# Softplus logarithms in PSUM, scan end states kept by transfers, and a new placement of a section's pieces

## What was changed

ScalarE's logarithm of softplus goes into a shared PSUM bank in place of the tile `soft` (from section 1 on), and VectorE's `delta` reads it there; so each section but the first has four more users of the two shared banks ("ln"), and what waited for `delta` waits for the emptied bank. ScalarE's copies of the last columns are gone: the sync engine issues one transfer per state from `h` to `carry`, 128 partitions x 4 single numbers, in sections 0 to 2 and 4 to 6 (96 in all). The ring of scans `h` grows from 8 to 12 buffers (three states), the ring of `ch` shrinks from 6 pairs to 4. The tables of steps are rewritten; the one for the last section, with its changes of the same kind, is cut here.

```diff
@@ -41,8 +41,9 @@
 FT = 4
 RD, LEAD = 8, 6
-RH = 8
-RC = 6
+RH = 12
+RC = 4
+RK = 4
 RB = 2
 LAG = 6
 HALF_SEC = SEC // 2
@@ -52,28 +53,28 @@
 PLAN = {
-    "xi": [0, 0, 1, 2, 2, 2, 2, 3, 3, 3, 4, 4, 5, 5, 5, 5], "skip": [5, 6, 7, 8], "x1T": [6, 9],
-    "ygT": [10, 11, 12, 13], "conv": [13, 14, 15, 15, 17, 17, 19, 19, 20, 20, 21, 22, 23, 23, 23, 25], "rt": [26],
-    "out": [27, 28, 28, 28, 29, 29, 30, 30, 32, 32, 33, 33, 35, 35, 35, 35], "cnt": [32],
-    "xp": [34, 35, 37, 37, 37, 38, 38, 38], "xpT": [40],
-    "z": [44, 45, 45, 45, 46, 46, 48, 48, 48, 48, 49, 50, 53, 54, 54, 54], "dxT": [56, 57, 58, 58], "xnT": [61, 62],
-    "take_xnT": [0, 0], "halo": [1], "take_xi": [1, 3, 7, 9], "take_x1T": [11, 11], "take_ygT": [12, 12, 13, 14],
-    "rstd1": [19], "norm": [20, 21, 22, 24], "silu": [26], "gate_exps": [32], "take_xp": [40],
-    "abs": [46, 47, 47, 48], "soft": [47, 47, 47, 50], "take_xpT": [43], "rstd2": [39], "x1": [54, 54, 58, 58],
-    "take_dxT": [59, 59, 60, 60], "gate": [5, 6, 6, 6], "stats1": [11, 12, 12, 14],
-    "tap": [18, 18, 20, 20, 24, 24, 26, 26], "choose": [27, 28, 28, 29], "place": [33, 33],
-    "residual": [29, 31, 34, 36], "delta": [51, 51, 52, 53], "take_z": [47, 51, 53, 55], "shift1": [17],
-    "gate_inputs": [29], "gates": [34], "dispatch": [34, 36, 36, 40, 40, 43, 50, 50], "dx": [49, 50, 50, 52],
-    "shift2": [50], "input": [46, 48, 48, 48],
+    "xi": [0, 0, 1, 2, 2, 2, 2, 2, 3, 3, 4, 4, 5, 5, 5, 5], "skip": [5, 6, 7, 8], "x1T": [7, 9],
+    "ygT": [10, 11, 12, 13], "conv": [14, 14, 15, 15, 17, 17, 19, 19, 20, 20, 20, 22, 23, 23, 23, 25], "rt": [25],
+    "out": [27, 27, 28, 28, 28, 29, 30, 30, 32, 32, 33, 33, 35, 35, 35, 35], "cnt": [31],
+    "xp": [35, 36, 36, 38, 38, 39, 39, 39], "xpT": [41],
+    "z": [43, 43, 44, 44, 44, 44, 45, 45, 51, 51, 51, 51, 52, 52, 53, 53], "dxT": [55, 57, 58, 58], "xnT": [60, 61],
+    "take_xnT": [0, 0], "halo": [1], "take_xi": [1, 1, 7, 10], "take_x1T": [9, 12], "take_ygT": [12, 13, 13, 16],
+    "rstd1": [15], "norm": [21, 22, 23, 23], "silu": [26], "gate_exps": [32], "take_xp": [41],
+    "abs": [45, 47, 47, 47], "soft": [46, 47, 48, 49], "take_xpT": [43], "rstd2": [42], "x1": [55, 57, 57, 58],
+    "take_dxT": [59, 59, 60, 60], "gate": [5, 5, 6, 6], "stats1": [11, 11, 13, 14],
+    "tap": [16, 18, 20, 21, 24, 24, 25, 26], "choose": [28, 28, 28, 29], "place": [33, 34],
+    "residual": [31, 31, 34, 36], "delta": [49, 49, 50, 50], "take_z": [44, 45, 52, 54], "shift1": [15],
+    "gate_inputs": [29], "gates": [34], "dispatch": [34, 36, 36, 40, 40, 42, 50, 50], "dx": [47, 49, 50, 50],
+    "shift2": [42], "input": [45, 45, 46, 46],
 }
 LAST_PLAN = {
...
 }
...
@@ -111,6 +112,9 @@
             if f < NSEC:
                 order += [("xp", f) for j in due(c, k, "xp") if j == 2 * DG - 1]
                 order += [("xpT", f) for j in due(c, k, "xpT")]
+                for j in due(c, k, "soft"):
+                    order += [("ln", f, j - 1)] if j else []
+                    order += [("ln", f, j)] if j == DG - 1 else []
                 order += [("dxT", f, j) for j in due(c, k, "dxT")]
                 order += [("z", f, j // 4) for j in due(c, k, "z") if j % 4 == 3]
             if c + 2 < NSEC:
@@ -140,9 +144,19 @@
 UNIT = {name: n for n, name in enumerate(ORDER)}
+def fills(name):
+
+    return sum(1 for other in ORDER[:UNIT[name] + 1] if other[0] != "ln")
+
+
+def is_saved(n):
+
+    return (n // NST) % PERB != PERB - 1
+
+
 def saved(n):
-    return sum(1 for m in range(n + 1) if (m // NST) % PERB != PERB - 1)
+    return sum(1 for m in range(n % RK, n + 1, RK) if is_saved(m))
 SAVED = [saved(n) for n in range(NSEC * NST)]
@@ -347,7 +361,7 @@
         u_done = sem("u_done")
         decay_done = sem("decay_done")
         scans = sem("scans")
-        carry_done = sem("carry_done")
+        carry_done = [sem(f"carry_done_{s}") for s in range(RK)]
         ch_done = sem("ch_done")
         y_done = sem("y_done")
         gated = sem("gated")
@@ -420,7 +434,7 @@
             return emptied[UNIT[name] % 2]
         def wait_filled(eng, *name):
-            eng.wait_ge(filled, UNIT[name] + 1)
+            eng.wait_ge(filled, fills(name))
         def wait_emptied(eng, *name):
             eng.wait_ge(emptied[UNIT[name] % 2], UNIT[name] // 2 + 1)
@@ -467,6 +481,14 @@
                 store_c(f)
                 sp.wait_ge(dt_stored, 16 * f)
                 sp.dma_start(soft[:, DG - 1, 0:SEC], dt_rows[f, :].partition_broadcast(P)).then_inc(dt_in, 16)
+
+            def save_carry(n):
+
+                if is_saved(n):
+                    sp.wait_ge(scans, DG * (n + 1))
+                    first = DG * n % RH
+                    with nc.allow_non_contiguous_dma(reason="one number per scan"):
+                        sp.dma_start(carry[:, n % NST, :], h[:, first:first + DG, SEC - 1]).then_inc(carry_done[n % RK], 16)
             def load_x(s):
                 if s:
@@ -514,6 +536,8 @@
                     if c < LAST and 8 * j <= PLAN["take_xp"][0] < 8 * (j + 1):
                         wait_emptied(sp, "xp", f)
                         spread_dt(f)
+                    save_carry(NST * c + 2 * j)
+                    save_carry(NST * c + 2 * j + 1)
                     if 8 * c + RB + j < ALL // 8:
                         load_c(8 * c + RB + j)
                     if c == LAST and j == 0:
@@ -602,7 +626,10 @@
                 pool.tensor_scalar(shift2[:, :], shift2[:, :], -1.0, None, ALU.mult).then_inc(shift2_made, 1)
             def make_dx(f, g):
-                pool.wait_ge(delta_done, DG * f + g + 1)
+                if f:
+                    wait_emptied(pool, "ln", f, g)
+                else:
+                    pool.wait_ge(delta_done, g + 1)
                 pool.wait_ge(xc_done, DG * (f + 1))
                 pool.tensor_tensor(dx[:, g, 0:SEC], delta[:, f % 2, g, :], xc[:, g, :], ALU.mult)\
                     .then_inc(dx_done, 1)
@@ -774,8 +801,10 @@
         def _(act):
             def exp_decay(k):
                 c, n, g = k // STEPS, k // DG, k % DG
-                if k % STEPS < DG:
-                    act.wait_ge(delta_done, DG * c + g + 1)
+                if k % STEPS < DG and c:
+                    wait_emptied(act, "ln", c, g)
+                if k < DG:
+                    act.wait_ge(delta_done, g + 1)
                 least(act, scans, k - RD + 1)
                 act.activation(decay[:, k % RD, :], delta[:, c % 2, g, :], ACT.Exp,
                                scale=nega[:, n % NST, g:g + 1]).then_inc(decay_done, 1)
@@ -797,14 +826,6 @@
                 act.activation(uT[:, n % 2, i, :], source, ACT.Copy,
                                scale=bcT[:, c % 2, i, 1 + n % NST:2 + n % NST]).then_inc(uT_act, 1)
-            def save_carry(n):
-
-                if (n // NST) % PERB != PERB - 1:
-                    act.wait_ge(scans, DG * (n + 1))
-                    first = DG * n % RH
-                    act.activation(carry[:, n % NST, :], h[:, first:first + DG, SEC - 1], ACT.Copy)\
-                        .then_inc(carry_done, 1)
-
             def front_rstd(s):
                 act.wait_ge(mv1_done, QT * (s + 1))
                 act.activation(veps[:, :], mv[:, :, 1], ACT.Ln, bias=eps[:, 0:1]).then_inc(veps1_done, 1)
@@ -900,7 +921,11 @@
                     act.activation(soft[:, g, 0:SEC], soft[:, g, 0:SEC], ACT.Exp, scale=-1.0).then_inc(soft_exp, 1)
                 else:
                     act.wait_ge(soft_exp, DG * f + g + 1)
-                    act.activation(soft[:, g, 0:SEC], soft[:, g, 0:SEC], ACT.Ln, bias=1.0).then_inc(soft_ln, 1)
+                    result = soft[:, g, 0:SEC]
+                    if f:
+                        least(act, emptied_by("ln", f, g), UNIT["ln", f, g] // 2)
+                        result = bank_of("ln", f, g)
+                    act.activation(result, soft[:, g, 0:SEC], ACT.Ln, bias=1.0).then_inc(soft_ln, 1)
             def take_dxT(f, i):
                 wait_filled(act, "dxT", f, i)
@@ -977,8 +1002,6 @@
                         make_uT(n + 1, 2)
                     if n + 1 < NST * NSEC and k % DG == 2 and not pool_makes(n + 1):
                         make_uT(n + 1, QT - 1)
-                    if n and k % DG == 2:
-                        save_carry(n - 1)
                     if r >= 0:
                         for j in due(c, k, "take_x1T"):
                             take_x1T(r, j)
@@ -1430,8 +1453,8 @@
                 c, n, g = k // STEPS, k // DG, k % DG
                 dve.wait_ge(decay_done, k + 1)
                 dve.wait_ge(u_done, k + 1)
-                if g == 0 and n >= 2:
-                    least(dve, carry_done, SAVED[n - 2])
+                if g == 0 and n >= RH // DG:
+                    least(dve, carry_done[(n - RH // DG) % RK], 16 * SAVED[n - RH // DG])
                 if k % 2 == 0:
                     least(dve, ch_done, (k - RH) // 2 + 1)
                 start = carry[:, n % NST, g:g + 1] if c % PERB else 0.0
```

(18 more changed lines are left out.)

## What the kernel has to compute

```python
xp = einsum('bli,pi->blp', x, x_proj_w)            # x: convolved, SiLU
delta = softplus(xp[..., :1] * dt_w[:, 0] + dt_b)
Bp, Cp = xp[..., 1:DS + 1], xp[..., DS + 1:]
dA = exp(delta[..., None] * -exp(A_log))
dB = delta[..., None] * Bp[:, :, None, :] * x[..., None]
h = dA_t * h + dB_t                                # for every token, channel, state
y = einsum('bdn,bn->bd', h, C_t) + x * D_skip
```

## Where the time went without the edit

| | |
|---|---|
| time, median of 3 runs | 1293.32 us (1293.3 to 1296.0) |
| time of the profiled execution | 1296.53 us |
| its span | 1294.8 us |
| busy over the span: PE, DVE, ACT, POOL | 91%, 68%, 72%, 67% |
| ACT busy from 256 to 736 us (five windows of 96 us) | 88.50, 91.16, 88.63, 89.53, 91.38 us |
| PE busy in the same windows | 89.54, 85.13, 88.46, 86.47, 87.38 us |
| DVE busy in the same windows | 82.21, 83.83, 82.08, 80.06, 86.99 us |
| POOL busy in the same windows | 78.13, 80.26, 84.36, 82.85, 83.78 us |

### Its profile

One profiled execution on the slowest core, in us unless ns is written; L12 is line 12 of the kernel. 1 busy time (PEld: TensorE's weight loads), 2 busy tenths in 40 slices (PEclk: granted clock), 3 DMA queues, 4 the chain that ended last, 5 costly groups with the idle time before them and its releaser, 6 DMA issues.

```text
span 1294.8 us, 20372 instructions
## 1 busy us (share of the span) xinstructions
PE 1173.3 (91%) x7486; PEld 1008.2 (78%) x7486; DVE 874.7 (68%) x1252; ACT 936.8 (72%) x1599; POOL 865.1 (67%) x561
## 2 busy tenths in 40 slices
PE   8898898899979889997998999898879999999995
PEld 6777797788769778976987897788668777777774
DVE  4697888879888988987898888898861111111125
ACT  4899999999899989989898988998921111111115
POOL 1497877877897798889779978998953221211245
PEclk9998999899989999999999999898989999999998
DMA  3144120121212122111211201133302322333345
GB/s 87 51 125 131 40 76 33 43 88 44 65 43 91 41 67 82 50 51 43 82 39 67 69 33 37 48 115 111 111 25 82 69 54 85 94 102 102 93 123 199
DMA packets 62082, 96.89 MB, mean 75 GB/s; under 512 B 9591, under 2 KB 47628, under 8 KB 61854
## 3 DMA queue, kind: packets, MB, share of 16 engines
q1 hardware_dynamic: 51406, 79.13, 18.7%
q0 software_dynamic: 10032, 15.13, 5.2%
q10 hardware_dynamic: 544, 1.31, 0.3%
HBM read 73.47 MB, written 27.65 MB: 78 GB/s over the span
## 4 chain that ended last, share of the span: by engine, by line
PE 59%; ACT 19%; DVE 8%; POOL 7%; issue 5%; DMA 2%; POOLq 0%; DVEq 0%; ACTq 0%; SPq 0%
PE banks L1423 11%; PE banks L1412 11%; PE banks L1094 10%; PE banks L1105 8%; DVE h L1438 6%; ACT decay L780 6%; ACT uT L797 5%; PE banks L1138 5%; POOL ch L632 3%; PE banks L1208 3%; PE banks L1152 2%; PE banks L1117 2%; PE banks L1162 2%; POOL slot_rows L661 2%; PE banks L1184 2%
## 5 line engine op out<-in xcount | busy, mean ns | idle before, releaser
L632 POOL TENSOR_TENSOR ch<-h,c_bc 128x1024 f32<-128x1024 f32 x255 | 601.8, 2374 | 111.2 <-DVE h L1438 95.6
L1438 DVE TENSOR_TENSOR_SCAN h<-decay,carry,banks 128x512 f32<-128x512 f32 x384 | 474.3, 1265 | 73.0 <-PE banks L1094 47.8
L1094 PE MATMUL banks<-ident,uT 128*128 128x128 f32 x2048 | 330.4, 286 | 75.2 <-DVE h L1438 31.0
L780 ACT ACTIVATE decay<-delta,nega 128x512 f32<-128x512 f32 x512 | 359.6, 713 | 31.2 <-DVE h L1438 28.8
L1094 PEld LDWEIGHTS banks<-ident,uT 128*128 128x128 f32 x2048 | 249.3, 146 | 137.2 <-DVE h L1438 68.0
L1105 PE MATMUL banks<-ident,ch 128*128 128x128 f32 x2048 | 315.3, 281 | 1.7 <-POOL ch L632 1.6
L1105 PEld LDWEIGHTS banks<-ident,ch 128*128 128x128 f32 x2048 | 250.6, 146 | 2.4 <-POOL ch L632 2.4
L1066 ACT ACTIVATE hid<-banks,b_sb 128x640 f32<-128x640 f32 x64 | 50.8, 794 | 221.0 <-PE banks L1412 221.0
L726 POOL DMA_INDIRECT y_rows<-eo_w,gidx x35 | 54.3, 1550 | 202.2 <-DVE eo_w L1730 196.9
L1438 DVE TENSOR_TENSOR_SCAN h<-decay,banks 128x512 f32<-128x512 f32 x128 | 150.7, 1208 | 35.7 <-PE banks L1094 31.1
L797 ACT ACTIVATE uT<-dxT_odd,bcT 128x512 f32<-128x512 f32 x232 | 158.5, 710 | 0.0
(11 more groups left out here) (183 smaller groups left out, 1528.4 us busy)
## 6 DMA issues: line engine op xcount, KB each, us to landing
c_bc<-c_rows SPq DMA_DIRECT2D x64, 512.0 KB, 3.7
w_even<-in_w_dram SPq DMA_DIRECT2D x8, 1024.0 KB, 6.9
w_odd<-in_w_dram SPq DMA_DIRECT2D x8, 1024.0 KB, 7.5
slot_rows<-rows POOLq DMA_DIRECT2D x1, 5160.0 KB, 25.9
xg<-slot_rows SPq DMA_DIRECT2D x7, 645.0 KB, 4.3
x_in<-in_x_dram SPq DMA_DIRECT2D x8, 512.0 KB, 6.4
xb<-in_x_dram SPq DMA_DIRECT2D x8, 512.0 KB, 7.3
y_rows<-rows SPq DMA_DIRECT2D x8, 512.0 KB, 6.4
```

Source lines behind the costliest of these rows:

```text
L632: pool.tensor_tensor(ch[:, j % RC, :, :], h[:, k % RH:k % RH + 2, :], c_bc[:, q % RB, n % 2:n % 2 + 1, :].to_broadcast([P, 2, SEC]), ALU.m ...
L780: act.activation(decay[:, k % RD, :], delta[:, c % 2, g, :], ACT.Exp, scale=nega[:, n % NST, g:g + 1]).then_inc(decay_done, 1)
L1094: mm = pe.transpose(u_ps[k % 2][:, tcol(i)], uT[:, n % 2, i, g * P:(g + 1) * P], ident[:, :])
L1438: dve.tensor_tensor_scan(h[:, k % RH, :], decay[:, k % RD, :], u_ps[k % 2], start, ALU.mult, ALU.add).then_inc(scans, 1)
```

## Forecast, written ahead of the run

ScalarE was taken as tightest engine (busy 449 of 480 us), though not alone on the path. About 11 us back from removed copies, less two or three for the banks, placement at zero, gave 1284.5 us, range 1268 to 1300.

## On the chip

The kernel now needs 1.0% more time.

The changed kernel took 1307.59 us (median of four runs, 1304.19 to 1311.06), the kernel before 1293.5 us beside it: ratio 1.0105, 95% interval 1.0075 to 1.0134, so it is slower by 1.05%, about 14 us. The profile after is of the fastest of the four, 1304.19 us, the profile before of an execution of 1296.53 us, so the two traces show about 8 of the 14 us.

The account below looks back on a forecast made before the run.

Parts of the forecast that it names:

- the new placement: The rewritten tables of steps: put at zero, with an uncertainty of several microseconds either way.
- 60% of 18.7 us of ScalarE's removed copies: ScalarE, 96 copies of last columns at 195 ns: about 60% of 18.7 us comes back, 11 us.
- the 98 us of the forecast: Section length: removed copies were put at 3.1 us in each of six sections of about 98 us.
- The transfers and the smaller ring of `ch`: Transfers expected in time, priced at zero; smaller ring to cost nothing but at a section's start.
- The logarithms' turns in the two shared banks: Banks held until delta is made: 1 us of waits per section, 7 us, partly hidden; two or three in the sum.
- The forecast's way to a slower kernel: Shared banks stall TensorE's pieces and ScalarE 3 us in each of seven sections, ending near 1305 us; slower: 0.21.

## Afterwards

### Why the prediction was wrong

The forecast was 1284.5 us, 9 us faster; the kernel took 1307.6 us, 14 us slower (ratio 1.0105). **The main cause is the new table of steps, above all its softplus stretch.** The new tables on the old code alone made the kernel 1.49% slower (1316.4 us); all of the new code on the old tables, but for z's steps, made it 0.24% faster (1292.6 us). Putting only the softplus pieces and z of the changed kernel back to about their old steps brought it level with the kernel before (1296.6 us, ratio 1.0003).

- **The forecast put the new placement at zero: this step failed.** The placement costs about 17 us within the new code (1.0105 over 0.9976 is 1.3%) and 19 us on the old code. The old table made softplus's four inputs at steps 46 to 48 and VectorE's `delta` at 51 to 53; the new one asks for the inputs at 45 and 46 and for `delta` at 49 and 50. Yet the row of dt that the inputs read leaves ScalarE at step 41 (40 before), and in section 3 it landed 8.0 us after that; so ScalarE waited 10.6 us for it in all, 0.9 before. ScalarE then has four inputs, four absolute values and two exponentials to make, with decays between, before the first logarithm: in section 3 this took from 473.7 to 482.8 us, and VectorE wanted it at 480.4. VectorE, which takes its work in order, stood 32.8 us in all at `delta` for logarithms, with scans behind it; nothing of that before. Steps 44 to 60 of the first seven sections grew from 229.5 to 242.9 us; the rest of those sections kept its length within 1 us. The diff gave the distance in steps between each producer and its consumer, and the trace before gave ScalarE's work between them; the forecast did not set one against the other.
- **The forecast let 60% of 18.7 us of ScalarE's removed copies come back, 11 us: this term was too high in both factors.** With the copies replaced by transfers, the two rings changed and nothing else, the kernel took 1292.3 us against 1295.5 beside it, 3 us less. The 18.7 us are 96 recorded durations of 195 ns, but ScalarE's next operation began 99 ns after a copy's start (median), and its busy time fell by 8.3 us only. And little of that came back: ScalarE was busy 449 of 480 us, yet in steps 0 to 44 of the sections the time did not move without the copies (536.3 and 536.9 us over seven sections), while its decays waited longer for scans (28.8 to 33.1 us in all). The gain came from steps 44 to 60 (229.5 to 227.3 us) and the last section. In such a softplus stretch of the changed kernel ScalarE was busy 12.60 of 12.60 us, TensorE 6.24: there ScalarE sets the pace, and a busy share over whole sections does not show it. (The sections are also longer than the 98 us of the forecast: 107 to 116 us from first scan to first scan.)
- **The transfers and the smaller ring of `ch` were put at zero, and no cost of either is seen.** The 96 transfers landed in 2.0 us at the median, 15.8 at most; the forecast took 4.4 us from one load. With transfers and rings alone scans waited 3.5 us for `ch`, as before. The transfers were not timed apart from the copies that they replace.
- **The logarithms' turns in the two shared banks, allowed 7 us and put at two or three in the sum: no such cost is seen.** Code with and without them, both on the old tables (z's steps moved in the one with them), took 1292.6 and 1292.3 us. That is a balance, since they also shorten `delta`, which the forecast left out: 28 of them took 38.2 us before and 18.6 us after. On the old tables that time went into waits of scans for ScalarE's decay: 42.5 us with the logarithms in PSUM, 23.9 us with the transfers alone.
- **The forecast's way to a slower kernel, about 1305 us by stalls on the shared banks, had nearly the time and not the cause:** with logarithms in SBUF and no such turns, the new tables made VectorE wait 33.1 us for them all the same.
- **A rival that the runs rule out as the main cause is TensorE's clock.** In steps 44 to 60 of the first seven sections TensorE ran 44 us at 1.2 GHz in place of 2.4 in both profiles. At the same granted clock over the span, 0.967, the kernel before took 1293.3 to 1294.7 us and the changed one 1304.2. It has a part in the placement's cost all the same: in steps 32 to 36 the five kernels with the new tables ran 11.7 to 19.8 us at 1.2 GHz, the three with the old ones 3.1 to 3.2. But the kernel with the softplus pieces put back has the most of it, 19.8 us, and is level with the kernel before.

The two halves of the softplus stretch were not parted further: `delta`, its product with x, and z alone put back gave half of what all softplus pieces gave (1302.1 us, ratio 1.0054), ScalarE's pieces the other half. So it is not known how much of the first half is z's earlier filling by TensorE. VectorE's 24.1 us of waits at the copies of z were no part of the loss: with those copies alone put later the waits went, and the kernel took 1308.2 us. The kernel with the softplus pieces put back still took 4.0 us more than the one with all of the old tables (1296.6 and 1292.6 us, measured together); by their traces 2.0 us more lie in steps 0 to 44 and 3.5 in steps 44 to 60, less what the last section and the experts give back. What causes these was not looked into.

### What to carry to other kernels

When a table of placements is rewritten, check every pair of producer and consumer for the work that the producer's engine has to do between the two steps: here a consumer put two steps earlier, on an engine that takes its work in order, held up the scans behind it, whatever the busy shares said. Before pricing work removed from the busiest engine, take from the trace how much later the next operation starts because of it, not its recorded duration, and take the pace of the loop by stretches of its steps; here ScalarE was 93% busy, and of 18.7 us of recorded work 8.3 us of busy time and 3 us of time came back. Time code and placement apart, since a small gain of one can hide behind a larger loss of the other.

### What the hardware showed that had not been expected

VectorE's `delta`, 128x512 from two tiles in SBUF, took 665 to 2836 ns in the kernel before (median 713); with one of the two in PSUM 678 to 689 ns in the changed kernel. In the kernel before, the long ones lie beside GpSimd's work on SBUF: each of the 13 over 750 ns ended 0.55 to 0.56 us after the end of a GpSimd operation that ran beside it. One such place, by the timelines of GpSimd and VectorE (the first of the two `delta` is the long one, 2.59 us):

```profile
477.21 2.34 POOL L632 TENSOR_TENSOR ch<-h,c_bc 128x1024 f32<-128x1024 f32 x1
...
477.52 3.19 DVE L1471 SCALAR_TENSOR_TENSOR delta<-delta,xi 128x512 f32<-128x512 f32 x2
```

The Trainium skill, "SBUF — State Buffer", section "SBUF: two separate sides", says that of a VectorE operation with two SBUF inputs and a GpSimd operation that reads SBUF, the one that starts first holds a shared pair of ports for its whole instruction and the other waits; these durations agree. ScalarE's logarithm was 38 ns shorter into PSUM (578 ns) than into SBUF (616 ns).

With the new tables TensorE stood still for 1.97 us in section 2 and 1.96 us in section 3 just before step 32, and in section 3 its granted clock then fell: 0.53 from 448.40 to 451.80 us, but 1.00 at the same place in section 2. Steps 28 to 36 took 1.5 us longer in section 3. In the profiles, three of sections 1 to 6 of the changed kernel and none of the kernel before show a lower clock in steps 32 to 36. Why some sections and not others was not settled. From one execution of a kernel to the next the time goes with the clock granted over the span: the kernel before (28 executions, 1292.7 to 1300.0 us) took 1293.3 us at 0.967 and 1300.0 us at 0.960, the changed kernel 1304.2 us at 0.967 and 1311.1 us at 0.961.
